# Eight rounds of bucket sorting instead of six, with work of the start and the tail placed on other engines, in a graph layer's edge kernel

## The diff under test

There are eight rounds instead of six, of 16 blocks at the start and 35 at the end; each round has 50 pages beside those of its blocks, so there are 1182 pages instead of 1082. The pages of the round before the last that don't fit at 3.6 an iteration go into the tail, ahead of the last round's. One-hots of the last round are made by ScalarE, VectorE and GpSimd in turn, and from round 3 on VectorE makes every fourth. The clear of the node sums goes from GpSimd to ScalarE, that of the edge rows and zeros from VectorE to GpSimd (only the columns that need it). ScalarE issues the loads of edge features. VectorE's order within an iteration is changed, and the addition of BE2 to x is cut in groups and done ahead of the tail.

```diff
-ROUNDS = (32, 55, 75, 85, 80, 64)
+ROUNDS = (16, 40, 65, 75, 70, 50, 40, 35)
+DVE_HELPS_FROM = 3
+FULL_PACE = 3.6
+BE2_FROM = FIRST[-4] + 20
-def by_vector(q):
-    return q >= FIRST_PAGE[LAST] and q % 3 != 0
+BY_ACT, BY_DVE, BY_POOL = range(3)
+def maker(q):
+    if q >= FIRST_PAGE[LAST]:
+        return (BY_ACT, BY_DVE, BY_POOL)[q % 3]
+    return BY_DVE if page_round(q) >= DVE_HELPS_FROM and q % 4 == 3 else BY_ACT
+def made(by, q):
+    return sum(maker(n) == by for n in range(q))
...
+BEFORE_TAIL = int((TAIL - FIRST[LAST] - SETTLE) * FULL_PACE) // 2 * 2
+PAGES_AT.update(spread(range(FIRST_PAGE[LAST - 1], FIRST_PAGE[LAST - 1] + BEFORE_TAIL), FIRST[LAST] + SETTLE, TAIL))
+PAGES_AT.update({TAIL + k: list(range(q, min(q + TAIL_PAGES, PAGES)))
+                 for k, q in enumerate(range(FIRST_PAGE[LAST - 1] + BEFORE_TAIL, PAGES, TAIL_PAGES))})
...
-            x_from = BLOCKS - 2 * X_DMAS - SLOTS
+            x_from = FIRST[LAST - 2]
             for i in range(ITERATIONS):
-                if i + SLOTS < BLOCKS:
-                    load(i + SLOTS)
...
-            nc.gpsimd.memset(node_sums[:], 0.0).then_inc(sums_zeroed, 1)
+            nc.gpsimd.memset(zeros[:], 0.0).then_inc(zeros_made, 1)
+            nc.gpsimd.memset(rows_sb[:, :, :, SUMMED:], 0.0).then_inc(rows_set, 1)
+            nc.gpsimd.memset(rows_sb[:, :, :, COUNT:COUNT + 1], 1.0).then_inc(rows_set, 1)
...
+            def make_hot_place(q):
+                used(pool, page_ready, q)
+                until(pool, page_summed, q - PLACE_SLOTS + 1)
+                for t in range(PAGE_TILES):
+                    op = nc.gpsimd.tensor_scalar(hot_place[q % PLACE_SLOTS][:, t, :], minus_iota[:],
+                                                 page_in[q % PAGE_SLOTS][:, t, PLACE:PLACE + 1], None, ALU.is_equal)
+                op.then_inc(places_by_pool, 1)
+            for q in range(FIRST_PAGE[LAST], PAGES):
+                if maker(q) == BY_POOL:
+                    make_hot_place(q)
...
+            def load(b):
+                until(act, h1_done, b - SLOTS + 1)
+                act.dma_start(edge_in[b % SLOTS][:], edges_t[b]).then_inc(edges_in[b % SLOTS], 16)
...
+            nc.scalar.mul(node_sums[:], one[:, 0:1].unsqueeze(2).to_broadcast([P, CPP, SUMMED]), 0.0).then_inc(sums_zeroed, 1)
             act.wait_ge(weights_in, 16 * WEIGHTS)
             for i in range(-2, ITERATIONS):
                 if i + 2 < BLOCKS:
                     relu1(i + 2)
+                if i + 2 + SLOTS < BLOCKS:
+                    load(i + 2 + SLOTS)
...
-            for b in range(FIRST[1]):
+            for b in range(FIRST[1] // 2):
                 count_buckets(b)
             pe.wait_ge(weights_in, 16 * WEIGHTS)
+            layer1(0)
+            for b in range(FIRST[1] // 2, FIRST[1]):
+                count_buckets(b)
...
-            nc.vector.memset(zeros[:], 0.0).then_inc(zeros_made, 1)
-            for k in range(ROW_SLOTS):
-                then(nc.vector.memset(edge_rows[k][:], 0.0))
-                nc.vector.memset(edge_rows[k][:, :, COUNT:COUNT + 1], 1.0).then_inc(rows_set, 1)
...
-                for q in PAGES_AT.get(i - 1, []):
+                adds = list(PAGES_AT.get(i - 1, []))
+                for q in adds[:1]:
+                    add_page(q)
+                if 0 <= i + RANK_LEAD + 1 < BLOCKS:
+                    make_hot(i + RANK_LEAD + 1)
+                for q in adds[1:2]:
+                    add_page(q)
+                hots = [q for q in PAGES_AT.get(i + PLACE_LEAD, []) if maker(q) == BY_DVE]
+                for q in hots[:1]:
+                    make_hot_place(q)
+                for q in adds[2:3]:
+                    add_page(q)
+                if 0 <= i + RANK_LEAD - 1 < BLOCKS:
+                    find_place(i + RANK_LEAD - 1)
+                for q in adds[3:]:
                     add_page(q)
                 if 0 <= i + RANK_LEAD - 1 < BLOCKS:
                     choose_dest(i + RANK_LEAD - 1)
+                if i == -2:
+                    make_bias()
+                    find_slots(0)
...
+                if 0 <= i - BE2_FROM < GROUPS:
+                    add_be2(i - BE2_FROM)
...
-            nc.vector.tensor_tensor(xb[:], x_sb[:], BE2.unsqueeze(1).to_broadcast([P, CPP, H]), ALU.add).then_inc(xb_ready, 1)
```

More of the change, by code:

```diff
@@ L129 @@
 TAIL = BLOCKS + 2
[L130 to L133, removed]
+PAGES_AT = merged(*(spread(range(FIRST_PAGE[r], FIRST_PAGE[r + 1]), FIRST[r + 1] + SETTLE, FIRST[r + 2] + SETTLE)
+                    for r in range(LAST - 1)))
+BEFORE_TAIL = int((TAIL - FIRST[LAST] - SETTLE) * FULL_PACE) // 2 * 2
+PAGES_AT.update(spread(range(FIRST_PAGE[LAST - 1], FIRST_PAGE[LAST - 1] + BEFORE_TAIL), FIRST[LAST] + SETTLE, TAIL))
+PAGES_AT.update({TAIL + k: list(range(q, min(q + TAIL_PAGES, PAGES)))
+                 for k, q in enumerate(range(FIRST_PAGE[LAST - 1] + BEFORE_TAIL, PAGES, TAIL_PAGES))})
+ITERATIONS = max(PAGES_AT) + 2
 PADS_AT = merged(*(spread([(r, c) for c in range(0, END_COLS, 4)], FIRST[r] + 2, FIRST[r + 1] - 2)
@@ L253, in build @@
         h1 = [sb(f"h1_{k}", [P, BLOCK]) for k in range(2)]
-        edge_rows = [sb(f"edge_rows{k}", [P, TPB, ROW]) for k in range(ROW_SLOTS)]
+        rows_sb = sb("rows_sb", [P, ROW_SLOTS, TPB, ROW])
+        edge_rows = [rows_sb[:, k] for k in range(ROW_SLOTS)]
         hot = [sb(f"hot{k}", [P, TPB, BUCKETS], BF16) for k in range(HOT_SLOTS)]
@@ L345, in build @@
         places_by_dve = sem("places_by_dve")
+        places_by_pool = sem("places_by_pool")
         page_summed = sem("page_summed")
@@ L405, in load @@
             def load(b):
-                until(sp, h1_done, b - SLOTS + 1)
                 sp.dma_start(edge_in[b % SLOTS][:], edges_t[b]).then_inc(edges_in[b % SLOTS], 16)
@@ L467, in _ @@
                     load_page(q)
-                if i == x_from - 2:
+                if i == x_from - 8:
                     load_node_weights()
@@ L495, in _ @@
                                     pattern=[[1, P]], channel_multiplier=-1).then_inc(consts_made, 1)
-            nc.gpsimd.memset(node_sums[:], 0.0).then_inc(sums_zeroed, 1)
+            nc.gpsimd.memset(zeros[:], 0.0).then_inc(zeros_made, 1)
+            nc.gpsimd.memset(rows_sb[:, :, :, SUMMED:], 0.0).then_inc(rows_set, 1)
+            nc.gpsimd.memset(rows_sb[:, :, :, COUNT:COUNT + 1], 1.0).then_inc(rows_set, 1)
+            nc.gpsimd.memset(eps[:], EPS).then_inc(eps_made, 1)
+            for q in range(2):
+                nc.gpsimd.memset(mean_var[q][:], 1.0).then_inc(eps_made, 1)
+            pool.wait_ge(rows_set, 2)
             def scatter(b):
@@ L517, in _ @@
             pool.wait_ge(row_made, 1)
-            pool.wait_ge(xb_ready, 1)
+            pool.wait_ge(xb_ready, GROUPS)
             for s in steps(GROUPS, 2, HB):
@@ L533, in make_hot_place @@
             def make_hot_place(q):
-                n = sum(not by_vector(earlier) for earlier in range(q))
+                n = made(BY_ACT, q)
                 k = n % 2
@@ L546, in make_hot_place @@
                                      scale=-4.0).then_inc(places_by_act, 1)
+            def load(b):
+                until(act, h1_done, b - SLOTS + 1)
+                act.dma_start(edge_in[b % SLOTS][:], edges_t[b]).then_inc(edges_in[b % SLOTS], 16)
             act.wait_ge(eps_made, 3)
             nc.scalar.activation(first_root[:], eps[:], ACT.Sqrt)
+            act.wait_ge(dve_consts, DVE_CONSTS)
+            nc.scalar.mul(node_sums[:], one[:, 0:1].unsqueeze(2).to_broadcast([P, CPP, SUMMED]), 0.0).then_inc(sums_zeroed, 1)
             act.wait_ge(weights_in, 16 * WEIGHTS)
-            act.wait_ge(dve_consts, DVE_CONSTS)
             for i in range(-2, ITERATIONS):
@@ L554, in _ @@
                     relu1(i + 2)
+                if i + 2 + SLOTS < BLOCKS:
+                    load(i + 2 + SLOTS)
                 for q in PAGES_AT.get(i + PLACE_LEAD, []):
-                    if not by_vector(q):
+                    if maker(q) == BY_ACT:
                         make_hot_place(q)
@@ L663, in sum_page @@
                 used(pe, page_ready, q)
[L664 to L667, removed]
+                until(pe, (places_by_act, places_by_dve, places_by_pool)[maker(q)], made(maker(q), q + 1))
                 until(pe, page_added, (q // 2 - 1) * 2)
@@ L675, in _ @@
             pe.wait_ge(consts_made, POOL_CONSTS)
-            for b in range(FIRST[1]):
+            for b in range(FIRST[1] // 2):
                 count_buckets(b)
             pe.wait_ge(weights_in, 16 * WEIGHTS)
+            layer1(0)
+            for b in range(FIRST[1] // 2, FIRST[1]):
+                count_buckets(b)
             for i in range(-RANK_LEAD, ITERATIONS):
-                if 0 <= i + 2 < BLOCKS:
+                if 1 <= i + 2 < BLOCKS:
                     layer1(i + 2)
@@ L684, in _ @@
                 for r in range(len(ROUNDS)):
-                    if i == max(FIRST[r] - RANK_LEAD - 1, -RANK_LEAD):
+                    if i == max(FIRST[r] - RANK_LEAD - 1, -2):
```

(37 more changed lines are left out.)

## The program it belongs to

```
m = relu(h_E @ W1_w.T + W1_b)                 # 200000 x 256 -> 128
m = relu(m @ W2_w.T + W2_b)
m = m @ W3_w.T + W3_b
dh = segment_sum(m, src, num_segments=6250) / 30
h  = layernorm(h_V + dh, ln1_g, ln1_b)
dh2 = relu(h @ d1_w.T + d1_b) @ d2_w.T + d2_b
out = layernorm(x + layernorm(h + dh2, ln2_g, ln2_b))
```

## Baseline

| | us |
|---|---|
| median of 3 runs | 2346.05 (2343.2 to 2346.49) |
| the profiled execution, its own time | 2346.61 |
| its span in the trace | 2344.8 |
| PE busy | 1928.5 (82%) |
| DVE busy | 1426.2 (61%) |
| ACT busy | 1431.4 (61%) |
| POOL busy | 1581.2 (67%) |
| scatters on POOL, x1564 | 1528.4, and 520.4 idle before them, 409.6 of it "issue" |
| first step of POOL's scatters | starts at 41.8 |

### Profiler output for the unedited kernel

The page is one execution under the profiler, slowest core; times in us unless marked ns, Lnnn a source line. Parts: engine busy times, 40 slices in busy tenths (PEclk is TensorE's granted clock), DMA queues, the critical chain, the costliest instruction groups (busy, mean ns, idle before and its releaser), DMA issues.

```text
span 2344.8 us, 45573 instructions
## 1 busy us (share of the span) xinstructions
PE 1928.5 (82%) x10947; PEld 1401.7 (60%) x10947; DVE 1426.2 (61%) x5071; ACT 1431.4 (61%) x3535; POOL 1581.2 (67%) x1612
## 2 busy tenths in 40 slices
PE   6777788888888878888888888888898798867796
PEld 3444565565566555665656666656666576656575
DVE  8554565565566565565555656655655566567895
ACT  1111456555655556666665676767678798945497
POOL 3777777777777777777777777777777676700043
PEclk9898899999999999999999999999999999989899
DMA  5666787677777777777786887878788899767100
GB/s 172 206 192 195 212 246 240 213 236 230 239 233 227 236 220 236 225 231 236 234 244 205 251 253 241 243 239 255 229 264 253 240 283 305 246 183 191 46 24 36
DMA packets 309364, 509.48 MB, mean 217 GB/s; under 512 B 53808, under 2 KB 231088, under 8 KB 309104
## 3 DMA queue, kind: packets, MB, share of 16 engines
q1 hardware_dynamic: 259056, 400.78, 58.9%
q0 software_dynamic: 50048, 105.80, 12.8%
HBM read 356.71 MB, written 149.66 MB: 216 GB/s over the span
## 4 chain that ended last, share of the span: by engine, by line
POOL 26%; DMA 21%; issue 19%; PE 19%; DVE 12%; DVEq 2%; ACT 1%; POOLq 0%; SPq 0%; ACTq 0%
POOL bucket_rows L503 26%; DMA bucket_rows<-edge_rows,dest 21%; PE sum_ps L670 6%; PE h_ps L643 5%; PE h_ps L652 2%; DVE hot L784 2%; DVE node_sums L890 2%; DVE edge_rows L908 2%; PE h_ps L739 2%; DVE places_sb L872 1%; PE h_ps L730 1%; DVEq L883 1%; PE hist_ps L629 1%; DVE edge_rows L866 1%; DVE chosen L857 1%
## 5 line engine op out<-in xcount | busy, mean ns | idle before, releaser
L503 POOL DMA_INDIRECT bucket_rows<-edge_rows,dest x1564 | 1528.4, 977 | 520.4 <-issue 409.6
L643 PE MATMUL h_ps<-edge_in,weights_sb 128*128 128x512 f32 x1564 | 771.0, 616 | 0.0
L670 PE MATMUL sum_ps<-pages_sb,places_sb 128*128 128x130 f32 x4328 | 664.8, 290 | 94.2 <-DVE node_sums L890 92.9
L530 ACT ACTIVATE h<-h_ps,weights_sb 128x512 f32<-128x512 f32 x391 | 267.5, 684 | 745.9 <-PE h_ps L643 743.9
L670 PEld LDWEIGHTS sum_ps<-pages_sb,places_sb 128*128 128x128 f32 x4328 | 584.9, 200 | 191.2 <-issue 187.0
L541 ACT ACTIVATE apart_sq<-iota_p,pages_sb 128x128 f32<-128x128 f32 x1926 | 654.8, 388 | 63.2 <-PE sum_ps L670 47.0
L545 ACT ACTIVATE places_sb<-apart_sq,one 128x256 f32<-128x256 f32 x963 | 489.2, 508 | 31.3
L890 DVE TENSOR_TENSOR node_sums<-node_sums,sum_ps 128x130 f32 x1082 | 311.6, 288 | 318.1 <-PE sum_ps L670 204.7
L652 PE MATMUL h_ps<-weights_sb,h 128*128 128x128 f32 x3128 | 456.2, 293 | 32.2 <-DVE edge_rows L908 31.4
L861 DVE TENSOR_REDUCE dest<-chosen 128x4 int32<-128x196 f32 x391 | 139.7, 357 | 543.6 <-DMA bucket_rows<-edge_rows,dest 538.0
L652 PEld LDWEIGHTS h_ps<-weights_sb,h 128*128 128x128 f32 x3128 | 418.8, 208 | 43.5 <-issue 38.3
(11 more groups left out here) (102 smaller groups left out, 891.0 us busy)
## 6 DMA issues: line engine op xcount, KB each, us to landing
edge_in<-edges_t SPq DMA_DIRECT2D x391, 512.0 KB
pages_sb<-bucket_rows SPq DMA_DIRECT2D x1082, 132.0 KB
bucket_rows<-zeros SPq DMA_DIRECT2D x300, 132.0 KB
bucket_rows<-edge_rows,dest POOLq DMA_INDIRECT x1564
x_sb<-x SPq DMA_DIRECT2D x6, 512.0 KB
out<-places_sb SPq DMA_DIRECT2D x7, 256.0 KB, 2.0
out<-normed SPq DMA_DIRECT2D x6, 256.0 KB, 2.1
src_sb<-src_cols SPq DMA_DIRECT2D x1, 718.0 KB, 8.3
```

The lines of the kernel that those rows point to most:

```text
L503: pool.indirect_dma_start(buffers[round_of(b)], bass.IndirectOffsetOnAxis(ap=dest[b % ROW_SLOTS][:, t:t + 1], axis=0), edge_rows[b % ROW_S ...
L530: nc.scalar.activation(h1[b % 2][:], h1_ps[b % 2][:], ACT.Relu, bias=b1_sb[:, 0:1]).then_inc(h1_ready, 1)
L643: mm = nc.tensor.matmul(h1_ps[b % 2][:], w1_sb[:, k, :], edge_in[b % SLOTS][:, k, :], start=(k == 0), stop=(k == KC - 1))
L670: mm = nc.tensor.matmul(page_ps(q), hot_place[q % PLACE_SLOTS][:, t, :], page_in[q % PAGE_SLOTS][:, t, 0:SUMMED], start=(t == 0), stop=(t ...
```

## Measured

Change in run time: -2.7%.

The kernel takes 2282.07 us (2279.32 to 2284.51) for 2344.62 us of the kernel before, timed beside it: a ratio of 0.9734, 95% interval 0.9717 to 0.9752, or 62.5 us less. The prediction was 2298 us, between 2278 and 2322.

The account below looks back on a forecast made before the run. GpSimd's issue of scatters was taken to bound the kernel from 41.8 to 2058.5 us. Terms: 10 - 6 + 35 + 4 = 43 us, taken as 48 us for a possibly faster tail: 2298 us, between 2278 and 2322.

Parts of the forecast that it names:

- nothing in the change shortens a scatter: Stream: 1564 scatters of 1.29 us each, landing included, stay as long; gains come only ahead of the first and behind the last.
- 6 us for 100 more pages: Stream: 1182 pages for 1082 add PE work and DMA traffic, a loss of 6 us.
- 137 us to 102 us: Tail, from the scatters' end to the add of x: the last round's page sums end 35 us sooner.
- a faster tail: Tail: it may run faster than 0.73 us per page; the forecast went from 43 to 48 us.
- The 40 pages handed over: Tail: pages of the round before, ScalarE making three in four; 39 us, until 14 us behind the scatters' end.
- The 120 pages: Tail: the last round's remaining pages at 0.73 us each, with three engines making one-hots, take 88 us.
- The start: Ahead of the first scatter: shift, fewer counts and moved clears, less early counts, end this stage about 10 us sooner.
- the shift and for the clears that left VectorE: Ahead of the first scatter: shift from 5.61 to about 0.3 us, 5 us less; six clears with small neighbours, 4 us.
- The halved counts: Ahead of the first scatter: sixteen fewer counts save 4.4 us; 40 counts in the first four iterations take 3 us back.
- The edge loads on another queue: Edge feature loads: they do not wait on SyncE in any row read, so moving them is worth nothing.
- The add of x ahead of the tail: Behind the page sums: the add of x, 2.8 us and its waits, goes; 4 us less.
- The strongest way to a slower kernel: Stream: GpSimd starved 0.5 us per block for 115 iterations, no tail gain per page, early counts 20 us more: 2355 us.

## Looking back

### Why the prediction was nearly right, and where it was off

The kernel got 62.5 us faster where 48 us were forecast, at 2282.1 us, inside the range. The main cause lies in the tail, the time from the last scatter until all pages are added: 139.0 us before and 95.9 us after, 43.1 us less. Two things shorten it. The eight rounds, with 58 fewer pages of the last round and 40 older pages to fill the time in which the last scatters run, take 28.8 us (with six rounds in the changed kernel the tail is 124.7 us). GpSimd's third of the one-hots takes 14.1 us when it is put alone into the kernel before (124.9 us). The same third also shortens the scatters from 967 to 958 ns, which gives the stream 13.4 us. On one way from the kernel before to the kernel after, with each step measured:

| stage | GpSimd's third alone | all other moves between engines | eight rounds |
|---|---|---|---|
| ahead of the first scatter | 0.5 | 5.3 | 3.8 |
| the stream | 13.4 | 7.0 | -14.0 |
| the tail | 14.1 | 0.2 | 28.8 |
| node stage | -1.3 | 5.3 | -0.1 |
| whole kernel, medians | 26.8 | 16.2 | 19.4 |

The figures are us gained; the stages are of one trace each. The shares depend on the order: the eight rounds alone bring 7.2 us in the kernel before, and GpSimd's third, taken out of the changed kernel, costs 15.5 us.

1. The stream, from the first scatter to the last: the prediction said that nothing in the change shortens a scatter, and charged 6 us for 100 more pages. This step failed. The median scatter is 9 ns shorter, 14 us over 1564. The charge was too small: with the rest of the kernel alike, eight rounds make the stream 14.0 us longer than six in the changed kernel and 15.0 us in the old one; which wait takes them was not tried. The stream as a whole went from 2014.4 to 2008.0 us, 6.4 us less where a loss of 6 us was forecast: 12 of the 19.5 us by which the forecast's sum of 43 us was short. The tail has the other 8.

   What shortens a scatter was not to be read from the diff: the changed kernel with the tail's one-hots made by ScalarE and VectorE alone, as before, holds no tensor_scalar compare in GpSimd's program and has scatters of 967 ns, and with a single such instruction added behind all of them they take 958 ns and the kernel 2281.8 instead of 2297.6 us. Of ten kernels, the three without that instruction in GpSimd's program show 967 ns and the seven with it 958 ns. By which mechanism stays open, and so does whether an instruction of another kind would do the same.

   The Trainium skill, GPSIMD Engine Reference, section Instruction dispatch, says that each GpSimd instruction is looked up by its opcode and called in software; it states no dependence on what else the program holds, and no run here shows whether the lookup is the place.

2. The tail: 137 us to 102 us, 35 us less, was forecast, and 43.1 us measured; for a faster tail the forecast added 5 us to its sum, without a price for it. The mechanism was right and the size was off by 8 us, by two terms that pull against each other. The 40 pages handed over were to take ScalarE 39 us, from 25 us ahead of the last scatter's end to 14 us behind it. ScalarE makes its 30 one-hots of them in 34 us, but begins only 12 us ahead of the last scatter's start, since those of the pages before them fill it up to then (from 2018 us on it is busy 4.9 us in 5). So the last of the 40 is added about 24 us behind that start, some 22 us behind the scatter's end if that comes 2.3 us after its start, as in the kernel before. The 120 pages then take 72 us and not 88 us: their adds go at 0.61 us each, not 0.73 us.

   The old pace of 0.71 us was VectorE's: besides all adds of pages it made two one-hots in three, and TensorE waited for its adds 30 us of the 130 us behind the hole, and in the new tail 3.9 us of 70. Giving a third to GpSimd in the old order makes it 0.63 us, the changed kernel without that third 0.64 us, and the kernel with both 0.61 us (0.63 us with six rounds). Either one takes most of what there is, so in the changed kernel GpSimd's third saves 3 us of tail at most. There TensorE is the next limit: it is busy 55 of the 60 us from 2067 us.

   What the 40 pages fill is a hole of the kernel before: from 2047.7 to 2063.7 us, while the last scatters run and land, it sums no page.

3. The start, 10 us: 9.6 us measured, and the match of the total is partly luck. For the shift and for the clears that left VectorE 9 us were forecast. The moves between engines bring 5.8 us there (41.8 to 36.0 us, with six rounds), 4 us of it by the shift: with the clear back on GpSimd the shift takes 6.16 us instead of 0.52 us, even for half the columns, and the first scatter comes 4.0 us later. The halved counts were to bring 4.4 us less 3 us for the bursts of counts that follow. They bring 3.8 us (36.0 to 32.2 us, with six and eight rounds compared), since the bursts fall behind the first scatter; there they stretch a few scatters to 1.88 us.

   The Trainium skill, SBUF — State Buffer, section SBUF: two separate sides, describes a pair of ports that VectorE, in some of its forms, and GpSimd take in turn, each for a whole instruction. This case's traces agree in the main: in the kernel before the shift ends 0.1 us behind the clear of 5.73 us. With the clear back on GpSimd in the changed kernel, small clears follow it, and the shift ends 0.6 us behind the long one and right behind the last small one.

4. The edge loads on another queue, nothing: right. Issued by SyncE again the kernel takes 2281.65 us.

5. The add of x ahead of the tail, 4 us: the node stage is 3.9 us shorter. That add took VectorE 7.1 us at the head of the stage. No run undid this move alone, so the cause is argued from the traces and not shown.

6. The strongest way to a slower kernel, scatters starved by 0.5 us per block at 3.6 to 3.8 pages per iteration, did not come about. With ScalarE making all one-hots but those of the last round, it is 92% busy (275.96 of 300 us) and the stream still ends sooner, at 2033.2 us; the cost appears behind it, as 18.3 us more of tail.

### What to carry to other kernels

Smaller last bundles pay only as far as the engines that serve them have time: the same eight rounds brought 7.2 us in the kernel before and 19.4 us in the changed one. They cost the stream about the same in both (15.0 and 14.0 us), but with ScalarE making all one-hots of the 40 pages handed over, these held the tail up for 39 us and not 24 us. So count each engine's work per page first. Look at the tail in windows of 10 us: an empty stretch, here 16 us, can be filled with work that is already there. And compare the median duration of an instruction whose code was not changed: where it moved, as by 9 ns of 967 here, multiply it by its count before you explain the rest.

### What the runs showed of the hardware that was not expected

An indirect DMA on GpSimd (128 rows of 132 floats) takes 967 ns when GpSimd's program has memsets, iotas, selects and tensor_tensor additions and multiplications beside it, and 958 ns when it has at least one tensor_scalar compare too, even a single one that runs once behind all the scatters: start to start 1.27 against 1.26 us, 14.4 us over the stream of two kernels that differ in this one instruction and its unused output tile (2021.5 and 2007.1 us). And a VectorE shift of 128x64 integers that takes 0.52 us alone takes 6.16 us beside a GpSimd clear of 5.73 us.
